# The W_O stage of a head pair put off by one pair, and the sums of squares of the k norm taken in one pass

## What was changed

Two edits. In the norm of k, eight Squares of 64 columns, each with its own sum, become one Square of 512 columns on ScalarE and one reduction on VectorE, the form that q has already. And the work of a pair behind ctx_bf (W_O, its copy, the four transposes, the eight additions) goes into a function that is queued and run at the start of the next pair's emit_pair_ctx, ahead of its reciprocal; the last pair's is run at the end of the window. The reciprocal waits for the put-off additions, which still read rl_buf.

```diff
+            wo_q = []
+            wo_mark = [0]
...
-                        for hh in range(HHALF):
-                            P.step("ac", lambda a, hh=hh, ps=ps: a.activation(
-                                out=sqp_bf[:, hh * HD:(hh + 1) * HD],
-                                in_=ps[:, hh * HD:(hh + 1) * HD],
-                                func=AF.Square,
-                                accum_out=msq[:, hh:hh + 1]),
-                                wait=([(pe_pr, mm_done)] + r_sqp.waits()
-                                      + r_msq.waits()) if hh == 0 else [],
-                                inc=ac_pr if hh == HHALF - 1 else None)
-                        r_sqp.set(ac_pr)
+                        P.step("ac", lambda a, ps=ps: a.activation(
+                            out=sqp_bf[:], in_=ps[:, 0:GW],
+                            func=AF.Square),
+                            wait=[(pe_pr, mm_done)] + r_sqp.waits(),
+                            inc=ac_pr)
                         sq_mark = ac_pr.n
+                        P.step("dv", lambda v: v.tensor_reduce(
+                            out=msq[:],
+                            in_=sqp_bf[:].rearrange(
+                                "p (h f) -> p h f", f=HD),
+                            axis=AX.X, op=ALU.add),
+                            wait=[(ac_pr, sq_mark)] + r_msq.waits(),
+                            inc=dv_pr)
+                        r_sqp.set(dv_pr)
+                        red_mark = dv_pr.n
                         P.step("ac", lambda a: a.activation(
                             out=ln8[:], in_=msq[:], func=AF.Ln,
                             bias=c_rmseps[:], scale=c_inv64[:]),
-                            wait=[(ac_pr, sq_mark)], inc=ac_pr)
+                            wait=[(dv_pr, red_mark), ac_pr], inc=ac_pr)
...
+                    def emit_wo(p, rl_done):
+                        P.step("pe", lambda t: t.matmul(
+                            ps_d[:, :], woT_pair[:], ctx_bf[:], start=True,
+                            stop=True),
+                            wait=[dv_ao, (dv_su, SETUP)] + r_psd.waits(),
+                            inc=pe_ao)
...
+                        for qt in range(NQT):
+                            P.step("pe", lambda t, qt=qt: t.transpose(
+                                pt_x[:, qt * 128:(qt + 1) * 128],
...
+                                P.step("dv", lambda v, qt=qt, hi=hi, slot=slot, col0=col0: v.scalar_tensor_tensor(
+                                    out=x2_buf[:, col0:col0 + HD],
...
+                        r_ptx.set(dv_res)
+                        return dv_res.n
+
                     def emit_pair_ctx(p):
+                        if wo_q:
+                            wo_mark[0] = wo_q.pop(0)()
                         P.step("dv", lambda v: v.reciprocal(rl_buf[:],
                                                             l_buf[:]),
-                               wait=[ac_ex], inc=dv_res)
+                               wait=[ac_ex, (dv_res, wo_mark[0])],
+                               inc=dv_res)
...
-                        P.step("pe", lambda t: t.matmul(
-                            ps_d[:, :], woT_pair[:], ctx_bf[:], start=True,
-                            stop=True),
...
-                        r_ptx.set(dv_res)
+                        wo_q.append(lambda p=p, rl_done=rl_done:
+                                    emit_wo(p, rl_done))
...
                     while w1q:
                         w1q.pop(0)()
+                    while wo_q:
+                        wo_mark[0] = wo_q.pop(0)()
```

More of the change, by code:

```diff
@@ L790, in emit_slot_exp @@
                         r_S[spar].set(ac_ex)
+                    def emit_wo(p, rl_done):
[4 more added lines that the diff above has]
+                            inc=pe_ao)
+                        r_ctxbf.set(pe_ao)
+                        P.step("dv", lambda v: v.tensor_copy(attn_bf[:],
+                                                             ps_d[:, :]),
+                               wait=[pe_ao] + r_attnbf.waits(), inc=dv_ao)
+                        r_psd.set(dv_ao)
+                        ab_done = dv_ao.n
+                        for qt in range(NQT):
+                            P.step("pe", lambda t, qt=qt: t.transpose(
+                                pt_x[:, qt * 128:(qt + 1) * 128],
+                                attn_bf[:, qt * 128:(qt + 1) * 128],
+                                id_bf[:]),
+                                wait=([(dv_ao, ab_done)] + r_ptx.waits())
+                                if qt == 0 else [],
+                                inc=pe_ao if qt == NQT - 1 else None)
+                        r_attnbf.set(pe_ao)
+                        trn = pe_ao.n
+                        for qt in range(NQT):
+                            for hi in range(2):
+                                slot = hi * 4 + qt
+                                col0 = qt * D + p * 128 + hi * HD
+                                P.step("dv", lambda v, qt=qt, hi=hi, slot=slot, col0=col0: v.scalar_tensor_tensor(
+                                    out=x2_buf[:, col0:col0 + HD],
+                                    in0=pt_x[:, qt * 128 + hi * HD:
+                                             qt * 128 + (hi + 1) * HD],
+                                    scalar=rl_buf[:, slot:slot + 1],
+                                    in1=x2_buf[:, col0:col0 + HD],
+                                    op0=ALU.mult, op1=ALU.add),
+                                    wait=([(pe_ao, trn), (dv_res, rl_done),
+                                           (d_x2, x2_ready)]
+                                          if (qt == 0 and hi == 0) else []),
+                                    inc=(dv_res
+                                         if (qt == NQT - 1 and hi == 1)
+                                         else None))
+                        r_ptx.set(dv_res)
+                        return dv_res.n
```

## What the kernel has to compute

```python
# per layer; B, T, D = 32, 2048, 1024; H = 16 heads of HD = 64
x = x + attn(layernorm(x))
x = x + ffn(layernorm(x))          # 1024 -> 4096, exact gelu -> 1024

# attn
xh  = x.reshape(b, t, H, HD).transpose(0, 2, 1, 3)
q_c = (xh @ W_DQ.T) @ W_UQ.T
q   = concat([rms_norm(q_c), rms_norm(q_c) @ W_QR.T])     # 128 wide
k_c, v = split((xh @ W_DKV.T) @ W_UKV.T)
k   = concat([rms_norm(k_c), xh @ W_KR.T])
p   = softmax(q @ k.T * HD**-0.5 + causal)
out = (p @ v) @ W_O.T              # W_O is 64 x 64, the same for every head
```

## The kernel as it stood

| | |
|---|---|
| timed, two runs | 10984.59 and 11240.81 us (median 11112.7) |
| profiled execution, its own time | 10997.0 us |
| span of its slowest core | 10995.2 us (8 cores: 10956.8 to 10995.2) |
| busy in the span: PE / PEld / DVE / ACT | 53% / 25% / 43% / 26% |
| chain that ended last | PE 40%, DVE 34%, issue 12%, ACT 8% |
| granted TensorE clock, attention (about the first 32 of 40 slices) | 0.5 |

### Its profile

The page is one execution under the profiler, slowest core; times in us unless marked ns, Lnnn a source line. Parts: engine busy times, 40 slices in busy tenths (PEclk is TensorE's granted clock), DMA queues, the critical chain, the costliest instruction groups (busy, mean ns, idle before and its releaser), DMA issues.

```text
span 10995.2 us, 105065 instructions; the slowest of 8 cores (10956.8 to 10995.2 us)
## 1 busy us (share of the span) xinstructions
PE 5861.2 (53%) x29554; PEld 2744.4 (25%) x29865; DVE 4760.5 (43%) x16465; ACT 2820.4 (26%) x6430; POOL 137.6 (1%) x272
## 2 busy tenths in 40 slices
PE   3344545533444454343545543445455588777778
PEld 1122222212222222122222221122222233333333
DVE  4554545555555454555554545545455111111110
ACT  2323222233232322232222222232322112222111
POOL 0000000000000000000000000000000100000000
PEclk5555555555555555555555555555555799999998
DMA  0000000000000000000000000000000510111110
GB/s 18 20 2 18 3 18 2 16 5 18 20 1 2 18 3 18 20 1 20 2 19 1 3 18 20 2 18 3 16 1 1 105 37 22 39 39 39 39 37 23
DMA packets 67332, 192.42 MB, mean 18 GB/s; under 512 B 9192, under 2 KB 9232, under 8 KB 66768
## 3 DMA queue, kind: packets, MB, share of 16 engines
q0 software_dynamic: 36864, 83.90, 3.9%
q1 hardware_dynamic: 29904, 101.79, 2.7%
HBM read 168.89 MB, written 67.11 MB: 21 GB/s over the span
## 4 chain that ended last, share of the span: by engine, by line
PE 40%; DVE 34%; issue 12%; ACT 8%; another core or an unknown queue 2%; DMA 2%; DVEq 1%; POOL 0%; ACTq 0%; SPq 0%; POOLq 0%
DVE S_sb L732 8%; DVE PT L818 7%; PE ps_c L834 7%; PE pt_x L808 5%; PE pt_y L808 5%; PE ps_b L1093 4%; PE ps_a L1093 4%; PE ps_c L1070 4%; PE ps_d L1070 4%; DVE mcol L749 2%; ACT sqp_bf L566 2%; DVE qn_tok L587 2%; DVE kst L613 2%; DVE S_sb L742 2%
## 5 line engine op out<-in xcount | busy, mean ns | idle before, releaser
L779 ACT ACTIVATE P_A<-S_sb,negm,rstdq_win 128x256 bf16<-128x256 f32 (+15 forms) x512 | 661.5, 1292 | 3600.6 <-PE pt_y L808 2570.6
L834 PE MATMUL ps_c<-PT,vst 128*64 128x512 bf16 (+3 forms) x2560 | 734.9, 556 | 1188.4 <-DVE PT L818 1188.4
L719 PE MATMUL ps_s<-kst,qst 128*128 128x512 bf16 (+2 forms) x1265 | 648.8, 529 | 583.8 <-DVE S_sb L732 427.6
L818 DVE COPY PT<-pt_x 128x1024 bf16<-128x1024 bf16 (+1 forms) x640 | 407.6, 637 | 1013.5 <-PE pt_x L808 1013.2
L818 DVE COPY PT<-pt_y 128x1024 bf16<-128x1024 bf16 (+2 forms) x640 | 373.9, 584 | 1090.3 <-PE pt_y L808 1090.3
L732 DVE TENSOR_SCALAR_CACHE_REDUCE S_sb<-ps_s 128x512 f32<-128x512 f32 (+2 forms) x1152 | 673.6, 614 | 319.9 <-remote 196.5
L779 ACT ACTIVATE P_B<-S_sb,negm,rstdq_win 128x256 bf16<-128x256 f32 (+15 forms) x512 | 661.2, 1292 | 524.7 <-DVE negm L762 524.7
L808 PE MATMUL pt_x<-id_bf,P_A 128*128 128x128 bf16 x2304 | 358.8, 305 | 696.1 <-ACT P_B L779 675.5
L1105 DVE TENSOR_SCALAR ybf<-ps_a,b2col 128x512 bf16<-128x512 f32 x64 | 48.0, 750 | 1371.3 <-PE ps_a L1093 1371.3
L601 PE MATMUL pt_y<-id_bf,qn_tok 128*64 128x128 bf16 x1024 | 132.1, 309 | 929.0 <-DVE qn_tok L587 929.0
L834 PEld LDWEIGHTS ps_c<-PT,vst 128*64 128x64 bf16 x2560 | 204.4, 127 | 1492.1 <-issue 1492.1
(11 more groups left out here) (192 smaller groups left out, 8852.3 us busy)
## 6 DMA issues: line engine op xcount, KB each, us to landing
x_buf<-x SPq DMA_DIRECT2D x64, 512.0 KB, 7.1
x2s<-x_buf POOLq DMA_DIRECT2D x64, 512.0 KB, 5.9
x_buf<-x2s SPq DMA_DIRECT2D x64, 512.0 KB, 7.2
y<-x_buf SPq DMA_DIRECT2D x64, 512.0 KB, 4.3
xln<-x POOLq DMA_DIRECT2D x64, 256.0 KB, 3.9
xln<-x2s POOLq DMA_DIRECT2D x64, 256.0 KB, 5.2
w1b<-W POOLq DMA_DIRECT2D x32, 256.0 KB, 8.9
w2b<-W POOLq DMA_DIRECT2D x32, 256.0 KB, 8.1
```

What stands on the lines that cost most here:

```text
L719: P.step("pe", lambda t, h=h, qt=qt, off=off, w=w, ps=ps: t.matmul(ps[:, 0:w], qstack[h][:, qt * 128:(qt + 1) * 128], kstack[h][:, off:off ...
L779: P.step("ac", lambda a, P_sb=P_sb, po0=po0, klen=klen, slot=slot, spar=spar, rc=rc: a.activation(out=P_sb[:, po0:po0 + klen], in_=S2[spar ...
L818: P.step("dv", lambda v, par=par, qt_min=qt_min: v.tensor_copy(PT2[par][:].rearrange("p (h f) -> p h f", f=512) [:, :, qt_min * 128:512], ...
L834: P.step("pe", lambda t, hi=hi, grp=grp, v0=v0, par=par, qt_min=qt_min, j=j, nj=nj: t.matmul(ps_c[hi * HD:(hi + 1) * HD, qt_min * 128:512] ...
```

## On the chip

New time over old: 0.9897, so faster.

| | before | after |
|---|---|---|
| median of all runs | 10981.1 us (10 runs) | 10850.3 us (11 runs) |
| lowest | 10970.9 us | 10838.6 us |
| ratio of the undisturbed runs | | 0.9897, 95% interval 0.9872 to 0.9923 |
| profiled execution: own time, span of its slowest core | 10997.0, 10995.2 us | 10862.9, 10861.2 us |
| last pair of the last window ends at (from the trace) | 8516.1 us | 8383.9 us |

The kernel is about 131 us faster, 1.0%. All of it lies in the attention part: its end comes 132 us earlier, and the FFN takes as long as before. In some runs one die or both ran slower than in the rest; the medians hold these runs, the ratios leave most of them out.

A forecast was written before the change was run, and what follows sets the result against it. Attention was taken as bound by a relay between VectorE and TensorE with handovers, no engine full. The k norm's 38 us and the pairs' 22 us made 60 us from 10,997: about 10,940 us, range 10,870 to 11,015.

The forecast's parts named there:

- The k norm: Norm of k: one wide Square and a reduction take 1.5 us in place of 1.82; 128 x 0.3 = 38 us won.
- What a pair's end gives back: At a pair's end, VectorE's waits, copy and additions for W_O, 4.1 us in all, go away from there.
- What a pair's start costs: At the next pair's start, copy, transpose wait, additions and first probability transposes stand on the path: 3.8 us cost.
- The net: Pair's end gain less start cost: about 0.2 us won in 7 of 8 pairs, 112 x 0.2 = 22 us.
- The counter-case: pt_x holds up a pair's start beyond its end's gain, say 0.7 us net a pair, 78 us: 11,035 us.

## Review

### Why the prediction was wrong in size and mostly right in mechanism

The forecast was 10,940 us, 60 us less than before, with 10,870 as its lower bound. The kernel took 10,850.3 us, 131 us less. Some words for what follows: a window is 512 queries, with 8 pairs of heads, and a slot is one head of a pair with 128 of the queries. The end of a pair is the stretch from the copy to ctx_bf to the next slot's first work on VectorE. The start of a pair is the stretch from VectorE's last statistic (negm) ahead of the pair's probability transposes to the first copy of what they made to PT. **The main cause of the gain is that the W_O work of a pair was moved from the pair's end, where all the work behind it in the engines' order was held up by 4.07 us each time, to the next pair's start, where it costs only 3.3 us in the mean: its matmul is hidden there behind the first slot's scores, and in two of the eight pairs the rest fills time in which VectorE had idled.** Net that is 92 us over 112 pairs, of which the eighth pairs bring 41 and the fifth about 27. Put off alone it makes the kernel 85 us faster (lowest runs, 10978.7 and 10893.4 us), and in its trace 458 us less at the ends stand against 366 us more at the starts. The other part is the k norm: alone it makes the kernel 48 us faster (10978.7 and 10930.7 us), 45 us by its trace.

- **The k norm: right.** The forecast was 0.3 us for each of 128 groups of q, k and v, 38 us. From the Square to the Ln it took 1.82 us before and 1.52 after, as forecast, and a whole group went from 12.23 to 11.88: the step from the Ln to VectorE's scaling by the result became 0.05 us shorter as well, which makes the other 7 us. The Trainium skill, on the page "Perfetto Trace Analysis", section "Optimizing Scalar/DVE Operations", says that grouping into larger operations can raise throughput where the engine is saturated. ScalarE is not saturated here (26% of the span before), and it paid all the same, because VectorE stood waiting: one Square of 0.58 us and one reduction of 0.69, with their handovers, replaced eight Squares with their sums.

- **What a pair's end gives back: right.** Forecast 4.1 us, measured 4.07 (3.99 us of waiting and W_O work before, -0.08 after), 112 times.

- **What a pair's start costs: this term failed.** The prediction let the copy, the wait for the W_O transposes, the additions and the first probability transposes all stand bare at each of 112 starts, 3.8 us each, 426 us. Measured were 366 us, 3.3 us each. The 3.8 was worked out from one pair in the middle of a window with 16 key blocks, and that is nearly the dearest case (0.57 us before, 4.41 after, 3.8 more, so the row itself was read rightly). Three things were left out.
  - The eighth pair of a window has no slot behind it. VectorE idled there for the last exponential (2.38 us in a window with 16 key blocks), and the put-off work runs in that time. The start costs 0.9 to 2.1 us more, not 3.8. With the seventh pair's W_O alone put off, to the start of the eighth, the kernel took 10944.8 us (lowest 10942.4, against 10978.7), and its trace shows 41 us won, nearly half of the 92.
  - The fifth pair has a part of the next window's layernorm ahead of its last exponential, and such idle time arises too (0.25 to 1.53 us). It costs 1.6 to 2.9 us more, not 3.8; in 15 windows that is 23 us less than forecast. This is read from the traces of before and after; it was not tried alone.
  - In windows with fewer key blocks the first slot of the next pair is short, so the first transposes were less well hidden to begin with (1.15 us at the start with 4 key blocks, 0.57 with 16), and laying them bare costs 3.3 us there.
  - Against these stands the seventh pair. Its start cost 0.03 us before, because two copies of the next window's layernorm on VectorE hid the transposes, and 4.51 after.

- **The net was rounded down.** 4.1 less 3.8 is 0.3 and was written as "about 0.2", 22 us. The measured net is 0.82 us a put-off (92 / 112), the small difference of two sums of about 400 us. Of the 70 us between 22 and 92, 60 are the 0.5 us by which the start was priced too high, and 10 the rounding. The range said as much ("0.5 us in it is 56 us") and was still too narrow on that side.

- **The counter-case, pt_x holding up the pair's start so that the kernel becomes slower: it did not come, but the wait is real, and its weight was already in the sum.** TensorE waits 112 times for the additions, 220 us in the trace after. With the put-off transposes and their additions on pt_y the wait is gone, a start takes 3.4 us in place of 4.5, and the kernel takes 10742.7 us, 108 us less than the change as made (121 us by the traces). So the change loses through pt_x nearly as much as it gains in all. The Trainium skill, on the page "PSUM — Partial Sum Buffer", section "PSUM bank collisions raise a hardware error", has it that accesses of two engines must be kept apart by bank and quadrant (a quarter of the partitions), not by address; by that, other columns of pt_x (the PSUM tile that both write) would not have freed the transposes, only a tile in another bank. No run here shows it.

### What to carry to other kernels

Work that is moved along an in-order relay of engines is worth what it uncovers at the old place less what it covers up at the new one, and the new place has to be read in every form in which it occurs: first, middle and last round, with and without other work queued there. A round with nothing behind it, where an engine waits for another's last result, is a good place to put work off to; here one of seven rounds gave 41 of 92 us. Moved work takes its scratch buffer along: see who writes that buffer next at the new place, since using a second buffer that was free there gave 108 us more.

### What was not expected of the hardware

The profile gives core 1 of the kernel after a granted TensorE clock of 1.00 (the 2.4 GHz level) for pairs of the first window, and of 0.50 (1.2 GHz) for the same pairs of the fifth. Yet both stretches show the same busy times (us, then busy us and instructions of PE, PEld, DVE, ACT, POOL, then the clock, the DMA share and GB/s):

```profile
194.00:392.00 198.00, 66.08 (x344) 31.54 (x342) 117.28 (x446) 48.06 (x128) 1.06 (x2) 1.00 0.02 3
2281.00:2479.00 198.00, 66.14 (x345) 31.54 (x342) 117.16 (x446) 48.06 (x128) 1.06 (x2) 0.50 0.02 3
```

That does not show that the clock makes no difference to attention, for the matmuls themselves are as long at the one as at the other. Here are those of 128x512 in the two stretches, and then in a stretch of the FFN (8800 to 8900 us, clock 1.00):

```profile
L725 PE MATMUL ps_b<-kst,qst 128*128 128x512 bf16 x14 | 8.5, 609 | 8.1 <-DVE mcol L755 8.1
```

```profile
L725 PE MATMUL ps_b<-kst,qst 128*128 128x512 bf16 x14 | 8.5, 610 | 7.4 <-DVE mcol L755 7.4
```

```profile
L1086 PE MATMUL ps_c<-Xn2T,w1b 128*128 128x512 bf16 x120 | 28.3, 379 | 0.5 <-ACT hT L1097 0.5
```

They take 609 and 610 ns in attention and 379 ns in the FFN. Core 2 of the same execution is given 0.50 in the first stretch and shows the same times there (65.91 us of PE, 117.32 of DVE), and core 1's trace holds no record of its clock before 718 us. So the 1.00 of the first window is not borne out by the matmuls under it, and what a faster clock would give to attention no run here shows. A granted clock is worth a look beside the length of a matmul in the same stretch.

In the dense FFN the granted clock went with the time. In one execution of the kernel with pt_y, core 0 took 2452 us for the FFN at a mean granted clock of 0.90 and core 4 took 2585 us at 0.85, while their attention parts ended 3.5 us apart:

```profile
8263.00:10715.00 2452.00, 1917.81 (x9221) 878.79 (x9221) 403.29 (x1097) 497.85 (x797) 69.77 (x132) 0.90 0.16 43
```

```profile
8260.00:10845.00 2585.00, 2021.91 (x9044) 906.72 (x9220) 403.78 (x1097) 497.99 (x797) 69.76 (x132) 0.85 0.16 40
```

That is as large as the effect of the whole change, so each part of it was read from the attention stage and not from the span.
